# Decoder kernel, state-space stage: products with B kept in PSUM, convolution as shifted matmuls, softplus without a reciprocal, four decay buffers

## The diff under test

- VectorE writes the product with B into PSUM (bank 5 for the first half, over B itself for the second), and the scan reads it there. A B bank is free again after the scan, no longer after the product. C has one bank in place of two.
- The convolution goes from VectorE to TensorE: the taps are folded into the projection weights once, and each half is the sum in PSUM of four matmuls with the shifted, padded input in place of one.
- Softplus is computed as relu(v) + ln(1+e) with a correction, e = exp(-|v|), on ScalarE and VectorE; the reciprocal and several VectorE passes are gone. ScalarE has more passes, and its Silu of u and of z stand in two slots.
- Decays are in a ring of four buffers in place of two.

```diff
 # TensorE
+                def convolved(h):
+                    for k in range(4):
+                        ins = mm(banks[:, h, :], conv_w[:, h, k, :], xnt_pad[:, :, k:k + SEQ], start=k == 0, stop=k == 3)
+                    ins.then_inc(S["proj_psum"].sem, 1)
...
                     if slot == 3:
-                        project("l1_x0", NB).then_inc(S["proj_psum"].sem, 1)
...
+                        convolved(0)
+                    if slot == 5:
                         eng.wait_ge(*at("bc_rest"))
-                        project("l1_x1", OB).then_inc(S["proj_psum"].sem, 1)
+                        convolved(1)
...
-                def spread(n, at):
+                def spread_b(n, at):
                     if n >= 2:
-                        eng.wait_ge(*at("b_read", n - 1))
-                        eng.wait_ge(*at("c_ready", n - 1))
+                        eng.wait_ge(*at("scan_ready", 2 * n - 2))
                     mm(banks[:, 2 + n % 2, :], pick[:, n:n + 1].broadcast_to([NBC, P]), bc_now,
                        start=True, stop=True).then_inc(S["b_psum"].sem, 1)
-                    mm(banks[:, 4 + n % 2, :], ...
+                def spread_c(n, at):
+                    if n >= 1:
+                        eng.wait_ge(*at("c_ready", n))
+                    mm(banks[:, 4, :], ...
 # ScalarE
-                        if s >= 2:
-                            eng.wait_ge(*at("scan_ready", s - 1))
-                        eng.activation(wk(h), wk(8 + h), ACT.Exp, scale=l1w[:, h, 4 + n:5 + n])\
+                        if s >= 4:
+                            eng.wait_ge(*at("scan_ready", s - 3))
+                        eng.activation(decays[s % 4], wk(8 + h), ACT.Exp, scale=l1w[:, h, 4 + n:5 + n])\
...
+                            ins = eng.activation(soft_e[:, c], banks[:, 1 - h, :], ACT.Abs, bias=col(f"l1_dt{h}"))
+                            eng.activation(relu_dt[:, c], banks[:, 1 - h, :], ACT.Relu, bias=col(f"l1_dt{h}"))
...
+                        link(eng.activation(soft_l, soft_d, ACT.Ln))
+                        eng.activation(soft_r, soft_l, ACT.Exp, scale=-1.0).then_inc(S["soft_ready"].sem, 1)
 # VectorE
-                def conv(taps):
-                    for k in taps:
-                        for h in range(2):
...
-                                ins = STT(o, src, l1w[:, h, k:k + 1], o, ALU.mult, ALU.add)
...
-                        link(TS(soft_d, soft_e, 1.0, None, ALU.add))
-                        link(TS(soft_d, soft_d, 1.0, None, ALU.subtract))
-                        link(TS(soft_r, soft_d, 0.0, None, ALU.is_equal))
-                        link(TT(soft_d, soft_d, soft_r, ALU.add))
-                    if slot == 14:
-                        link(eng.reciprocal(soft_d, soft_d))
+                        TS(soft_d, soft_e, 1.0, None, ALU.add).then_inc(S["soft_one"].sem, 1)
+                        eng.wait_ge(*front.at("soft_one"))
+                        link(STT(soft_e, soft_d, 1.0, soft_e, ALU.subtract, ALU.subtract))
                     if slot == 15:
                         eng.wait_ge(*front.at("soft_ready"))
-                        link(TT(soft_d, soft_d, soft_e, ALU.mult))
-                        link(TT(soft_l, soft_r, soft_l, ALU.add))
-                        link(TT(soft_d, soft_d, soft_l, ALU.mult))
-                        link(STT(dt_held, dt_held, 0.0, soft_d, ALU.max, ALU.add))
+                        STT(soft_r, soft_e, -1.0, soft_r, ALU.mult, ALU.mult)
+                        link(STT(soft_l, soft_d, 1.0, soft_l, ALU.is_gt, ALU.mult))
+                        link(TT(soft_l, soft_l, soft_r, ALU.add))
                 def hand_over():
-                    TT(wk(6, 2), dt_held, u_held, ALU.mult)
-                    link(eng.tensor_copy(wk(8, 2), dt_held))
+                    link(TT(wk(8, 2), relu_dt, soft_l, ALU.add))
+                    link(TT(wk(6, 2), wk(8, 2), u_held, ALU.mult))
...
-                    db = wk(12 + h)
-                    ins = TT(db, wk(6 + h), banks[:, 2 + st % 2, :], ALU.mult)
...
+                    b = banks[:, 2 + st % 2, :]
+                    db = b if h else banks[:, 5, :]
+                    TT(db, wk(6 + h), b, ALU.mult).then_inc(S["db_ready"].sem, 1)
...
-                    eng.tensor_tensor_scan(wk(14 + h), wk(h), db, 0.0, ALU.mult, ALU.add)\
+                    eng.tensor_tensor_scan(wk(14 + h), decays[s % 4], db, 0.0, ALU.mult, ALU.add)\
```

More of the change, by code:

```diff
@@ L154, in per_group @@
         **{name: {L1A: 1} for name in (
[L155 to L159, removed]
+            "res_var_ready", "res_rstd_ready", "bc_high", "bc_rest", "bc_middle", "bc_held", "bc_ready", "held_moved")},
+        "u_ready": {L1A: 1}, "zs_ready": {L1A: 1},
+        "dtr_ready": {L1A: 1}, "soft_exp": {L1A: 1}, "soft_one": {L1A: 1}, "soft_ready": {L1A: 1}, "dt_ready": {L1A: 1},
+        "b_psum": states, "c_psum": states, "c_ready": states, "db_ready": steps,
         "da_ready": steps, "scan_ready": steps, "hc_ready": steps, "hc_used": steps,
@@ L251, in decoder @@
         xnt = sb("xnt", [P, NT])
-        xpad = sb("xpad", [P, 2, SEQS, SEQ + 3])
+        taps = sb("taps", [P, 2, 4, P])
         work = sb("work", [P, 20 * 512])
@@ L276, in decoder @@
         plug_step = ctx.enter_context(nc.semaphore("plug_step"))
+        conv_folded = ctx.enter_context(nc.semaphore("conv_folded"))
         a_exp = ctx.enter_context(nc.semaphore("a_exp"))
@@ L329, in decoder, with by_seq @@
         u_held, zs_held, soft_e, soft_d, soft_l, soft_r = pair
-        dt_held = wk(2, 2)
+        relu_dt = wk(2, 2)
+        conv_w = big[:, 0, 0:1024].rearrange("p (h k f) -> p h k f", h=2, k=4)
+        decays = [big[:, 0, 1024 + 512 * k:1536 + 512 * k] for k in range(4)]
+        xnt_pad = big[:, 1, 0:SEQS * (SEQ + 3)].rearrange("p (b s) -> p b s", s=SEQ + 3)
+        def by_seq(ap):
+            return ap.rearrange("p (b s) -> p b s", s=SEQ)
         rt_flat = RT[:, :, :, :].rearrange("p a b c -> p (a b c)")
@@ L514, in apart @@
             eng.wait_ge(loaded, N_LOADED)
-        N_LOADED = 16 * 19
+        N_LOADED = 16 * 20
         block = ctx.enter_context(nc.Block())
@@ L531, in _ @@
                 sp.dma_start(fbc[:, k, :], d[name].partition_broadcast(P)).then_inc(loaded, 16)
+            sp.dma_start(taps[:, :, :, :].rearrange("p h k f -> p (h k f)"), d["taps"].partition_broadcast(P))\
+                .then_inc(loaded, 16)
             sp.dma_start(route_bias[:, :], d["rbias"].partition_broadcast(P)).then_inc(loaded, 16)
@@ L1127, in start @@
                     at = front.at
-                    if slot == 2:
+                    if slot == 3:
                         eng.wait_ge(*at("xnt_psum"))
-                        eng.activation(xnt[:, :], NB, ACT.Copy).then_inc(S["xnt_ready"].sem, 1)
-                    if slot == 3:
+                        eng.activation(xnt_pad[:, :, 3:], by_seq(NB), ACT.Copy).then_inc(S["xnt_ready"].sem, 1)
+                    if slot == 5:
                         eng.wait_ge(*at("proj_psum", 1))
                         eng.activation(bc_next, OB[0:NBC, :], ACT.Copy).then_inc(S["bc_high"].sem, 1)
[L1135 to L1139, removed]
+                    if slot == 7:
                         eng.wait_ge(*at("bc_rest"))
@@ L1142, in start @@
                         eng.activation(bc_next[32:64], bc_rest[32:64], ACT.Copy).then_inc(S["bc_middle"].sem, 1)
[L1143 to L1147, removed]
+                        for h in range(2):
+                            eng.wait_ge(*at("proj_psum", 2 + h))
+                            ins = eng.activation(u_held[:, h * 512:(h + 1) * 512], banks[:, h, :], ACT.Silu,
+                                                 bias=col(f"l1_cb{h}"))
+                        ins.then_inc(S["u_ready"].sem, 1)
+                    if slot == 9:
                         for h in range(2):
@@ L1151, in start @@
                         ins.then_inc(S["zs_ready"].sem, 1)
-                        eng.wait_ge(*at("conv_ready"))
-                        for h in range(2):
[L1154 to L1157, removed]
+                    if slot == 11:
                         eng.wait_ge(*at("proj_psum", 6))
                         eng.activation(dtr, NB[0:8, :], ACT.Copy).then_inc(S["dtr_ready"].sem, 1)
-                    if slot == 12:
-                        eng.wait_ge(*at("dt_raw"))
-                        link(eng.activation(soft_e, dt_held, ACT.Abs))
+                    if slot == 13:
+                        eng.wait_ge(*at("bc_held"))
+                        for h in range(2):
+                            c = slice(h * 512, (h + 1) * 512)
+                            eng.wait_ge(*at("proj_psum", 7 + h))
+                            ins = eng.activation(soft_e[:, c], banks[:, 1 - h, :], ACT.Abs, bias=col(f"l1_dt{h}"))
+                            eng.activation(relu_dt[:, c], banks[:, 1 - h, :], ACT.Relu, bias=col(f"l1_dt{h}"))
+                        link(ins)
```

(95 more changed lines are left out.)

## The computation

```python
proj = jnp.einsum('bld,od->blo', x, W_in)                 # x is layer-normed
x_s, z, B_s, C_s, dt = jnp.split(proj, [256, 512, 528, 544], axis=-1)
xc = conv_general_dilated(swap(x_s), conv_w, padding=[(3, 3)],
                          feature_group_count=256)        # 4 taps per channel
x_s = _silu(swap(xc[..., :l] + conv_b[None, :, None]))
dt = softplus(einsum('blr,dr->bld', dt, W_dt) + b_dt)
A = -exp(A_log)                                           # 256 x 16 states
def step(h, inp):
    dt_t, u_t, b_t, c_t = inp
    h = exp(dt_t[..., None] * A) * h + dt_t[..., None] * b_t[:, None, :] * u_t[..., None]
    return h, einsum('bdn,bn->bd', h, c_t)
y = scan(step)(...) + x_s * D
out = residual + einsum('bld,od->blo', y * _silu(z), W_out)
return layernorm(out) * ln_g + ln_b
```

## The kernel as it stood

| What | us |
|---|---|
| Time before, median of 3 runs (lowest to highest) | 8781.54 (8778.56 to 8798.11) |
| Profiled execution, its own time | 8794.75 |
| Its span | 8792.8 |
| State-space stage, first to last scan starts | 2087.5 to 4009.6 |
| VectorE, product with B, 511 instructions in 2087 to 4010 us | 340.1, mean 0.666 |
| VectorE, first tap of the convolution, 30 instructions | 28.0, mean 0.971 |
| VectorE, bias of dt and softplus without the reciprocal, ten groups of lines 2386 to 2408 (15 groups of tokens) | 181.5 |
| VectorE, one product or sum of 128x1024 from two operands in SBUF (line 2402) | mean 1.225 |
| VectorE, one 128x1024 sum with a constant (line 2392) | mean 0.661 |
| TensorE, matmul that spreads B, bfloat16, 254 instructions | 131.0, mean 0.516 |

### Profiler output for the unedited kernel

The page is one execution under the profiler, slowest core; times in us unless marked ns, Lnnn a source line. Parts: engine busy times, 40 slices in busy tenths (PEclk is TensorE's granted clock), DMA queues, the critical chain, the costliest instruction groups (busy, mean ns, idle before and its releaser), DMA issues.

```text
span 8792.8 us, 100591 instructions
## 1 busy us (share of the span) xinstructions
PE 6054.8 (69%) x34496; PEld 3469.4 (39%) x34496; DVE 4864.4 (55%) x8362; ACT 2551.1 (29%) x3923; POOL 2305.4 (26%) x1941
## 2 busy tenths in 40 slices
PE   4888836665656566666778997877999886355443
PEld 2555524442211112113435774554444454343222
DVE  4655531116888888889654336666666664451001
ACT  2432202223433343333332003443333342011111
POOL 1222244222333333334200004444000221125222
PEclk9888858886766666667887557888999886557776
DMA  4001011114000000001100000000000001001112
GB/s 149 0 12 33 24 32 44 33 42 130 0 0 0 0 0 0 0 0 42 26 0 0 0 0 13 13 11 7 0 0 0 1 0 42 32 16 44 31 31 82
DMA packets 191085, 195.97 MB, mean 22 GB/s; under 512 B 33947, under 2 KB 174316, under 8 KB 189750
## 3 DMA queue, kind: packets, MB, share of 16 engines
q1 hardware_dynamic: 172438, 154.63, 5.9%
q0 software_dynamic: 18432, 38.31, 1.3%
HBM read 150.38 MB, written 80.90 MB: 26 GB/s over the span
## 4 chain that ended last, share of the span: by engine, by line
PE 38%; issue 22%; DVE 17%; POOL 10%; DMA 6%; ACT 5%; another core or an unknown queue 1%; DVEq 0%; SPq 0%; POOLq 0%; ACTq 0%
DVE work L2433 4%; PE banks L1224 3%; PE banks L1638 3%; PE banks L1222 3%; POOL rows L826 2%; PE banks L1535 2%; PE banks L1520 2%; PE banks L1277 2%; POOL slots L818 2%; DMA small<-slots 2%; PE banks L1315 2%; PE banks L1502 2%; DVE work L2424 2%; PE banks L1369 2%; POOL work L726 2%
## 5 line engine op out<-in xcount | busy, mean ns | idle before, releaser
L1726 PE MATMUL banks<-work,squares 128*128 128x512 f32 x1024 | 829.1, 906 | 726.3 <-POOL work L701 723.3
L726 POOL TENSOR_TENSOR work<-work,att_small 128x1024 f32<-128x1024 f32 x320 | 609.2, 1904 | 1542.2 <-DVE att_small L1933 1542.1
L2226 DVE TENSOR_TENSOR small<-small,banks 128x512 f32<-128x512 f32 (+2 forms) x320 | 192.7, 606 | 1443.4 <-PE banks L1654 1311.5
L701 POOL TENSOR_TENSOR work<-work 128x512 f32<-128x512 f32 x512 | 683.3, 1335 | 1076.3 <-DVE work L2433 985.7
L2433 DVE TENSOR_TENSOR_SCAN work<-work 128x512 f32<-128x512 f32 x512 | 805.1, 1573 | 149.5 <-ACT work L1190 81.1
L1726 PEld LDWEIGHTS banks<-work,squares 128*128 128x128 f32 x1024 | 214.0, 256 | 1235.4 <-POOL work L701 1195.2
L672 POOL TENSOR_TENSOR rstd<-vare,power 128x4 f32<-128x4 f32 x112 | 112.8, 1007 | 1951.2 <-DVE vare L1877 1837.1
L1904 DVE TENSOR_REDUCE att_small<-banks 128x16 f32<-128x1024 f32 (+1 forms) x320 | 387.5, 1211 | 420.4 <-PE banks L1277 419.5
L877 ACT ACTIVATE work<-banks 128x1024 f32<-128x1024 f32 x320 | 327.4, 1023 | 883.2 <-PE banks L1295 883.2
L1622 PE MATMUL banks<-squares,small 128*128 128x128 f32 x256 | 70.3, 429 | 643.4 <-DMA small<-slots 643.4
L1190 ACT ACTIVATE work<-work,l1w 128x512 f32<-128x512 f32 x512 | 356.3, 717 | 308.7 <-DVE work L2433 307.6
(11 more groups left out here) (332 smaller groups left out, 12169.0 us busy)
## 6 DMA issues: line engine op xcount, KB each, us to landing
slots<-in_slot_init SPq DMA_DIRECT2D x2, 10560.0 KB, 47.2
work<-in_ctx SPq DMA_DIRECT2D x80, 256.0 KB, 3.6
small<-slots SPq DMA_DIRECT2D x64, 264.0 KB, 2.9
work<-in_ctx SPq DMA_DIRECT2D x32, 512.0 KB, 4.2
work<-rows SPq DMA_DIRECT2D x64, 256.0 KB, 4.7
big<-in_ffn_l SPq DMA_DIRECT2D x1, 6144.0 KB, 18.8
big<-in_ffn_l SPq DMA_DIRECT2D x1, 5168.0 KB, 15.0
sel<-slots SPq DMA_DIRECT2D x32, 132.0 KB, 2.2
```

The lines of the kernel that those rows point to most:

```text
L701: eng.tensor_tensor(wk(16 + s % 2), wk(14 + s % 2), wk(18 + s // 2 % 2), ALU.mult)\
L726: eng.tensor_tensor(e, e, over(rc[(s - 1) % 2][:, 0:r], keys), ALU.mult)\
L1726: ins = mm(banks[:, 6 + h, :], ident, wk(16 + h), start=n == 0, stop=n == D_STATE - 1)
```

## A guess before measuring

VectorE was taken to pace the state-space stage, a group falling 23 us to about 97 us: 15 x 23 = 345 us, plus 10 from the last group and 5 from the stage's start, 360 us; 8420 us, 8335 to 8550.

## On the chip

The edit saved 5.4% of the run time.

The changed kernel takes 8314.1 us, the median of 4 runs (8297.09 to 8326.67), beside 8782.21 us for the kernel before. The ratio is 0.9462, with a 95% interval from 0.9441 to 0.9484: 468 us less. The forecast was 8420 us with 8335 to 8550 us as its range, so the direction was right and the gain was larger than the range allowed.

The account below looks back on a forecast made before the run.

Parts of the forecast that it names:

- the discount for TensorE: State-space stage: six more fp32 products per group in bursts of four would let only 23 of VectorE's 34 us through.
- the 34 us: State-space stage: time VectorE offers per group from lighter passes, undisturbed scans and fewer waits for decay, about 34 us.
- The 5 us at the stage's start: Start of the state-space stage: a gain of 5 us, counted once in the total of 360 us.
- VectorE's passes: VectorE per group: convolution, reciprocal, old softplus and bias go, six passes come; net 18.9 us less.
- The scan: VectorE's scan: with one operand in PSUM left alone by GpSimd, about 1.25 us each, 10 us less per group.
- The ring of four decay buffers: VectorE's waits for ScalarE's decay, 81.1 us in the stage: most of them go, about 5 us per group.
- The way to end slower: State-space stage: TensorE's clock stays low, a group takes 126 us in place of 120, near 8880 us; slower chance 0.04.

## Review

### Why the prediction was wrong in size and right in direction

**The main cause.** The state-space stage goes at VectorE's pace, and the change took 428.5 us off VectorE's busy time there (1698.2 to 1269.7 us): 180 us off the scans, which GpSimd's product no longer holds up, and 258 us off the convolution and the softplus. The stage, from the first scan to the last, became 471.0 us shorter and the kernel 468 us. With the product with B back in SBUF the kernel lost 207 us, with the old softplus 223 us, with the convolution back on VectorE 53 to 61 us, and with two decay buffers 28 us. These add up to more than 468 us: the old softplus also brought 56 us more idle time, and with the product in SBUF the scans lost more than they had lost before the change (257 us for 180).

**What failed: the discount for TensorE.** The prediction worked out that VectorE would offer 34 us per group of 120 us, and then expected only 23 us to come through, because TensorE gets six more fp32 products per group in bursts of four. The 11 us between the two were a judgement and not a sum. The stage gained 471.0/16 = 29.4 us per group. With three of the four taps left out, the six products' whole cost came out as 36.3/16 = 2.3 us per group, not 11. The prediction had seen that the scan can run ahead by two buffers, but it did not count how long that lasts: at 0.9 us per product (3.60 us for four at a granted clock of 1.00) a burst takes about as long as two steps of VectorE, 0.68 + 1.22 us each. In the whole stage VectorE waited 20.5 us for B and 13.3 us for GpSimd's product, 33.8/15 = 2.3 us per group. With 2.3 in place of 11 and all else as predicted, a group would have gained 31.7 us and the time been about 8782 - 15 x 31.7 - 15 = 8290 us, on the other side of the measured 8314 us. That the 34 us nearly held, 29.4 + 2.3 = 31.7, is in part luck: the ring of buffers gave 3 us less than forecast, and a wait that stood in no sum gave 4 us (both below). The 5 us at the stage's start did not come: the first scan started at 2090.2 us in place of 2087.5.

**VectorE's passes: right.** Forecast were 18.9 us per group less, from the convolution, the reciprocal and the rest of the softplus. The traces give (385.6 - 127.4)/15 = 17.2 us. The difference is that three of the new passes were priced too low: two take 1.5 and 2.2 us on average in place of 1.225, one 1.02 in place of 0.66. With GpSimd's product cut to a quarter of its columns the 2.2 us became 1.37.

**The scan: right in mechanism and nearly in size.** Forecast was that a scan with one operand in PSUM is left alone by GpSimd, 10 us per group less; the traces give 180.1/16 = 11.3 us. The two runs that test it agree: with the product in SBUF the scan's mean went from 1.221 to 1.726 us, and with GpSimd's product cut to a quarter of its columns it was at 1.224 us with both operands in SBUF. The Trainium skill, "SBUF — State Buffer", section "Who interferes with whom", states that a VectorE instruction with two SBUF inputs contends with a GpSimd instruction that reads SBUF, and calls the port pair that the two share an exclusive lock. The traces agree: with the product in SBUF all 412 scans that began beside GpSimd's product ended 1.08 us after it, and with one operand in PSUM all 512 took 1.219 to 1.222 us.

**The ring of four decay buffers: too high.** The prediction gave it 5 us per group, all of the 81.1 us for which the scan had waited for ScalarE's decay. With the ring back at two buffers the stage took 29.6 us more, 1.8 us per group. After the change 50.9 us of such waits are left, because ScalarE's other blocks with their table loads of 1.28 us last longer than the ring reaches.

**Not in the sum: the scan's wait for its own product.** Before the change, VectorE stood idle for 63.0 us, 0.19 us at a time, between the product with B and its scan, 3.9 us per group. After it 0.2 us are left. The line is of what the scan waited for in the changed kernel, in us and times:

```profile
  DVE banks L2419: 0.2, 1
```

It is not the product's place in PSUM that removed it, since with the product in SBUF only 16.2 us came back. The traces show what went: before the change, in 480 of 512 steps one or two of VectorE's own register and semaphore instructions, for the scan's other waits, ran between the product's end and the scan's start; after it, with the product in PSUM or in SBUF, in one of 512, and the scan starts 0.035 us after the product (median). The change gave this product a semaphore of its own for both halves; that this moved those instructions was not tried by itself.

**The way to end slower did not come.** The prediction's strongest way to a longer time asked for TensorE's clock to stay low. The granted clock rose from 0.68 to 0.85 of 2.4 GHz while TensorE's busy share of the stage rose from 1174.4/1922.1 = 61% to 69%. The extra products were not what raised it: without six of the eight the clock was 0.84. With the convolution back on VectorE it was 0.77, with the old softplus 0.78 and with the product in SBUF 0.79, so here it was in the main higher where the stage was shorter, but not in step with it: the convolution on VectorE had the lowest of these clocks and not the longest stage (1492.3 us, with 1639.5 and 1659.6 us for the other two). Why the clock rose, and what it is worth to the stage, was not measured; the 2.3 us for TensorE's products hold at 0.84 to 0.85.

### What to carry to other kernels

Where a VectorE instruction with two SBUF inputs shows two durations in one trace, look at what GpSimd does when it starts: writing one input to PSUM took 207 us off this kernel without removing an instruction. When work moves from a pacing engine to one that has idle time, price the new work by what is left after the buffers' slack, step by step, and not by its whole length: here three of the four products in each of two bursts of 3.60 us cost 2.3 us per group. Four decay buffers in place of two took 29.6 us off the stage and left waits of up to 2.5 us behind ScalarE's table loads, so look at the longest waits before a ring is priced at all of them.

### What the runs showed of the hardware that was not expected

- The scan's stretch beside GpSimd is not proportional to GpSimd's work. With GpSimd's product at 1.267 us the SBUF scan's median was 1.815 us, with 0.456 us it was 1.224 us. The first trace gives the rule of this case: over the 412 scans that began beside the product, the time was 1.08 us plus what was left of the product, to within 0.01 us. With the short product at most 0.13 us were left, less than the 0.14 us by which the undisturbed 1.224 us exceeds 1.08.
- A scan with one operand in PSUM took 1.221 us, no longer than one with both in SBUF (1.224 us), and the product written to PSUM 0.679 us beside 0.666 us written to SBUF. The Trainium skill, "VectorE: DVE Perf Modes", section "The TRN2 errata", gives a PSUM source a fixed cost of 120 cycles in place of 58, an estimate of 62/0.96 = 65 ns more by that page; no such cost shows in this scan, which has one operand in each place.
- Single-input passes are held up too: the softplus's sum with a constant over 128x1024 took 0.69 us at the stage's start, when GpSimd was idle, and 1.02 us on average within the stage. With GpSimd's product cut to a quarter of its columns its median was 0.695 us, with the whole product 1.150 us.
